# Expert tile rounds written out, two FFN groups behind the expert stage, two under the last scatter with the tile table

### Which function is being tuned?

```python
x = x + xattn(layernorm(x), ctx, ctx, w, u)      # two-directional RWKV over the 64 tokens of a row
xn = layernorm(x).reshape(-1, 128)               # 8192 tokens, D = 128
ys = geglu(xn @ Ws1 + bs1) @ Ws2 + bs2           # the FFN that all tokens pass, hidden 256
logits = (xn @ Wr + br) / 1.5                    # 12 experts
top_val, top_idx = top_k(logits, 2)
w = softmax(top_val)
yr = sum over the two experts e of w_e * (geglu(xn @ We1[e] + be1[e]) @ We2[e] + be2[e])   # hidden 384
out = x + ys + yr
```

### What was edited?

The tables lose the two columns that a loop round needed, and the tile body is emitted five times in Python on every engine; the counters `passed` with their increments go. The tiles' inputs lie in other buffers: eight in `hid`, seven behind the first 4H columns of `ct`, where the turned rows of groups 6 and 7 stay. The FFN of groups 0 to 3 accompanies groups 4 to 7 of the routing, groups 4 and 5 follow the last of them behind the counts, and groups 6 and 7 go to the third block. The experts' weights go two by two, 10 and 11 issued behind the fillings (`pad` rows behind each expert's region). The helpers of the FFN are unchanged, only moved so that both blocks can call them.

```diff
+        txT = [a[:, n * S:(n + 1) * S].bitcast(F16).rearrange("p (l n) -> p l n", l=2)
+               for a, m in ((hidw, 8), (ctw[:, 4 * H:], W - 8)) for n in range(m)]
...
-            return {4: (0, 1), 5: (2, 3), 6: (4, 5), 7: (6, 7), 8: (8, 9, 10, 11)}.get(g, ())
+            return tuple(range(2 * (g - HALF), 2 * (g - HALF) + 2))
...
-            return {4: (0,), 5: (1,), 6: (2, 3), 7: (4, 5), 8: (6, 7)}[g]
+            return {4: (0,), 5: (1,), 6: (2,), 7: (3, 4, 5)}[g]
+
+        LATE = (6, 7)
... SyncE, behind the fillings
+                for e in experts(NG + 1):
+                    weights(e)
... ScalarE and VectorE, behind the loop over the groups
-                    weights(experts(g)[2:])
+                weights(experts(NG))
+                weights(experts(NG + 1))
... VectorE
-                    if g == NG:
+                    if g == NG - 1:
                         table()
                     for n in more:
                         for h in range(2):
                             for f in range(KS):
-                                geglu(n, h, f)
+                                geglu(dve, n, h, f)
+                        if n == ffns(NG - 1)[-1]:
+                            spread()
                         for h in range(2):
-                            addffn(n, h)
+                            addffn(dve, n, h)
... TensorE
+                    if g == NG - 1:
+                        count()
                     for n in more:
-                        ups(n, 0)
-                        ups(n, 1)
-                        down(n, 0)
-                        down(n, 1)
+                        ups(pe, n, 0)
+                        ups(pe, n, 1)
+                        if n == ffns(NG - 1)[-1]:
+                            turn()
+                        down(pe, n, 0)
+                        down(pe, n, 1)
... the tiles
-            round_of(0, True, False)
-            round_of(1, False, False)
-            with eng.Fori(2, NT // W - 1) as i:
-                round_of(i, False, False)
-            round_of(NT // W - 1, False, True)
+            which = {}
+            for i in range(NT // W):
                 if kind == PE:
-                    which = {-1: entry(i, W), -2: entry(i, W + 1)}
+                    which = {c - W: which[c] for c in which if c >= W - 2}
                 for c in range(W):
                     which[c] = entry(i, c)
-                    body(i, c, which, first, last)
+                    body(i, c, which, i == 0, i == NT // W - 1)
... the third block
+            @block.tensor
+            def _(pe):
+                for n in LATE:
+                    ups(pe, n, 0)
+                    ups(pe, n, 1)
+                    down(pe, n, 0)
+                    down(pe, n, 1)
+
+            @block.scalar
+            def _(act):
+                for n in LATE:
+                    for h in range(2):
+                        for f in range(KS):
+                            gelu(act, n, h, f)
+
             @block.vector
             def _(dve):
-                for g in range(NG):
+                def total(g):
...
                     dve.wait_ge(y_in[g], 16)
+                    if g in LATE:
+                        dve.wait_ge(acc_done, 2 * g + 2)
...
+                for n in LATE:
+                    for h in range(2):
+                        for f in range(KS):
+                            geglu(dve, n, h, f)
+                        if h:
+                            total(n - LATE[0])
+                    for h in range(2):
+                        addffn(dve, n, h)
+                for g in range(len(LATE), NG):
+                    total(g)
```

More of the change, by code:

```diff
@@ L99, in xattn_ffn_kernel @@
         tileno = sb("tileno", [P, 1], F32)
-        tileE = sb("tileE", [1, NT // W, W + 2], I32)
-        tileR = sb("tileR", [1, NT // W, W + 2], I32)
+        tileE = sb("tileE", [1, NT // W, W], I32)
+        tileR = sb("tileR", [1, NT // W, W], I32)
         padat = sb("padat", [1, E], I32)
@@ L152, in xattn_ffn_kernel @@
         ctw = ct[:, :, :].rearrange("p t c -> p (t c)")
-        txT = ctw[:, 0:W * S].bitcast(F16).rearrange("p (s l n) -> p s l n", s=W, l=2)
-        tmeta = ctw[:, W * S:W * S + W * 4].rearrange("p (s h r) -> p s h r", s=W, h=2)
+        txT = [a[:, n * S:(n + 1) * S].bitcast(F16).rearrange("p (l n) -> p l n", l=2)
+               for a, m in ((hidw, 8), (ctw[:, 4 * H:], W - 8)) for n in range(m)]
+        at = 4 * H + (W - 8) * S
+        tmeta = ctw[:, at:at + W * 4].rearrange("p (s h r) -> p s h r", s=W, h=2)
         tgl = xn[:, :, :].rearrange("p j c -> p (j c)")[:, 0:KR * S].rearrange("p (k n) -> p k n", k=KR)
@@ L183, in xattn_ffn_kernel @@
         p_ty = p_y
-        passed = sem("passed")
         wu_in = sem("wu_in")
@@ L274, in grp @@
             return 2 * i + c
-        def alone(eng):
-            eng.sem_inc(passed, 1)
         def experts(g):
-            return {4: (0, 1), 5: (2, 3), 6: (4, 5), 7: (6, 7), 8: (8, 9, 10, 11)}.get(g, ())
+            return tuple(range(2 * (g - HALF), 2 * (g - HALF) + 2))
         def chain(g):
@@ L289, in ffns, with gelu @@
         def ffns(g):
-            return {4: (0,), 5: (1,), 6: (2, 3), 7: (4, 5), 8: (6, 7)}[g]
+            return {4: (0,), 5: (1,), 6: (2,), 7: (3, 4, 5)}[g]
+        LATE = (6, 7)
+        def gelu(act, g, h, f):
+            n = 4 * g + 2 * h + f
+            act.wait_ge(upg_done, n + 1)
+            if n <= 1:
+                act.wait_ge(parts_out, 16)
+            else:
+                act.wait_ge(hid_done, n - 1)
+            nc.scalar.activation(gl[:, f, :], (p_g, p_ct)[f], ACT.Gelu, scale=DOWN,
+                                 bias=vcol[:, E * 2 * KR + KS + f:E * 2 * KR + KS + f + 1]).then_inc(gl_done, 1)
@@ new lines, in geglu, with addffn @@
+        def geglu(dve, g, h, f):
+            n = 4 * g + 2 * h + f
+            dve.wait_ge(upa_done, n + 1)
+            dve.wait_ge(gl_done, n + 1)
+            if g >= 1:
+                dve.wait_ge(yp_done, 2 * (g - 1) + h + 1)
+            nc.vector.scalar_tensor_tensor(hid[:, h, f, :], (p_a, p_num)[f], vup[:, E * 2 * KR + f:E * 2 * KR + f + 1],
+                                           gl[:, f, :], ALU.add, ALU.mult).then_inc(hid_done, 1)
+        def addffn(dve, g, h):
+            dve.wait_ge(yp_done, 2 * g + h + 1)
+            at = acc[:, g * J + h * JH:g * J + (h + 1) * JH, :].rearrange("p j c -> p (j c)")
+            nc.vector.scalar_tensor_tensor(at, (p_y, p_den)[h], DOWN, at, ALU.mult, ALU.add).then_inc(acc_done, 1)
@@ new lines, in up, with upg @@
+        def up(bank, off, g, h, f):
+            cols = slice(off + f * P, off + (f + 1) * P)
+            xh, xl = xTs[g % 4][:, h, 0, :], xTs[g % 4][:, h, 1, :]
+            nc.tensor.matmul(bank, s1h[:, cols], xh, start=True, stop=False)
+            nc.tensor.matmul(bank, s1h[:, cols], xl, start=False, stop=False)
+            return nc.tensor.matmul(bank, s1l[:, cols], xh, start=False, stop=True)
+        def upg(pe, g, h, f):
+            n = 4 * g + 2 * h + f
+            pe.wait_ge(xT_done, 2 * g + h + 1)
+            if n >= 2:
+                pe.wait_ge(gl_done, n - 1)
+            else:
+                pe.wait_ge(quo_done, 2 * HB)
+            up((p_g, p_ct)[f], HS, g, h, f).then_inc(upg_done, 1)
@@ new lines, in upa, with down @@
+        def upa(pe, g, h, f):
+            n = 4 * g + 2 * h + f
+            pe.wait_ge(xT_done, 2 * g + 2)
+            if n >= 2:
+                pe.wait_ge(hid_done, n - 1)
+            up((p_a, p_num)[f], 0, g, h, f).then_inc(upa_done, 1)
+        def down(pe, g, h):
+            pe.wait_ge(hid_done, 4 * g + 2 * h + 2)
+            if g >= 1:
+                pe.wait_ge(acc_done, 2 * g + h - 1)
+            else:
+                pe.wait_ge(parts_in, 16)
+            for j in range(JH):
+                to = (p_y, p_den)[h][:, j * P:(j + 1) * P]
+                for f in range(KS):
+                    nc.tensor.matmul(to, hid[:, h, f, j * P:(j + 1) * P], s2[:, f, :], start=(f == 0), stop=False)
+                ins = nc.tensor.matmul(to, ones[:, :], b2s[:, E * C:(E + 1) * C], start=False, stop=True)
+            ins.then_inc(yp_done, 1)
@@ L293, in pair, with ups @@
+        def ups(pe, n, h):
+            for f in range(KS):
+                upg(pe, n, h, f)
+                upa(pe, n, h, f)
         def pair(n):
@@ L572, in weigh @@
                     nc.scalar.activation(ediff[:, :], diff[:, :], ACT.Exp, scale=1.0 / TAU).then_inc(ediff_done, 1)
[L574 to L583, removed]
                 def weights(es):
@@ L651, in _ @@
                 normed(4)
-                for g in range(HALF, NG + 1):
+                for g in range(HALF, NG):
                     this, *more = ffns(g)
[L654 to L668, removed]
+                    high(g)
+                    nc.scalar.preload_act_table_set("gelu_and_others")
+                    gelu(act, this, 0, 0)
+                    gelu(act, this, 0, 1)
```

(109 more changed lines are left out.)

### What did one profiled run look like?

One profiled execution on the slowest core, in us unless ns is written; L12 is line 12 of the kernel. 1 busy time (PEld: TensorE's weight loads), 2 busy tenths in 40 slices (PEclk: granted clock), 3 DMA queues, 4 the chain that ended last, 5 costly groups with the idle time before them and its releaser, 6 DMA issues. The chain is left out here.

```text
span 610.0 us, 16193 instructions
## 1 busy us (share of the span) xinstructions
PE 440.9 (72%) x4814; PEld 355.6 (58%) x4815; DVE 424.4 (70%) x1106; ACT 317.1 (52%) x572; POOL 327.7 (54%) x322
## 2 busy tenths in 40 slices
PE   5688406566445778995599999999998999998000
PEld 2277305465324445663489889978876888996000
DVE  3779986577775666755378888877756777886092
ACT  3473557645256676641266666756654656664000
POOL 4522303777774777762026676666763666676100
PEclk9897757558669789997789999999998999999555
DMA  8940200222120554246244454534432333210299
GB/s 224 257 106 2 88 27 27 84 89 80 59 87 27 165 157 126 86 125 176 47 67 90 97 93 90 92 86 80 70 72 55 74 80 70 55 42 14 108 420 298
DMA packets 115706, 62.38 MB, mean 102 GB/s; under 512 B 67635, under 2 KB 108817, under 8 KB 114608
## 3 DMA queue, kind: packets, MB, share of 16 engines
q1 hardware_dynamic: 106736, 44.51, 29.7%
q0 software_dynamic: 8896, 16.94, 9.2%
HBM read 24.54 MB, written 24.28 MB: 80 GB/s over the span
## 5 line engine op out<-in xcount | busy, mean ns | idle before, releaser
L1432 POOL DMA_INDIRECT expert_out<-dens,ct x150 | 167.3, 1115 | 119.5 <-issue 73.9
L467 POOL DMA_INDIRECT sorted_rows<-rows,slot x128 | 129.5, 1011 | 71.8 <-issue 49.9
L1374 ACT ACTIVATE xn<-p_nd,vcol 128x256 f32<-128x256 f32 x150 | 69.9, 467 | 65.4 <-PE p_nd L1321 62.8
L1413 DVE SCALAR_TENSOR_TENSOR ex<-p_ga,vup,xn 128x256 f32<-128x256 f32 x150 | 72.1, 481 | 33.3 <-ACT xn L1374 20.8
L1337 PE MATMUL p_cy<-region,rows 128*128 x450 | 90.1, 223 | 0.0
L1338 PE MATMUL p_cy<-region,rows 128*128 x450 | 89.2, 220 | 0.0
L1336 PE MATMUL p_cy<-region,rows 128*128 x450 | 87.5, 222 | 1.9 <-DVE dens L1392 1.9
L1402 DVE SCALAR_TENSOR_TENSOR rows<-ex,rows 128x768 f16<-128x768 f32 x75 | 71.9, 958 | 14.9 <-ACT rows L1363 9.5
L1363 ACT ACTIVATE rows<-ex 128x768 f16<-128x768 f32 x75 | 63.1, 842 | 5.3 <-DVE ex L1413 3.2
L1121 PE MATMUL p_xT<-identh,rows 128*128 128x128 f16 x128 | 15.1, 291 | 55.2 <-DVE rows L817 50.4
L1374 ACT ACTIVATE xn<-p_cy,vcol 128x256 f32<-128x256 f32 x75 | 35.6, 475 | 35.8 <-PE p_cy L1321 33.6
(11 more groups left out here) (239 smaller groups left out, 1164.3 us busy)
## 6 DMA issues: line engine op xcount, KB each, us to landing
region<-expert_out SPq DMA_DIRECT2D x8, 1024.0 KB, 12.3
wst<-in_L_ffn_We_dram SPq DMA_DIRECT2D x12, 384.0 KB, 3.7
ct<-in_ctx_dram SPq DMA_DIRECT2D x8, 512.0 KB, 6.5
acc<-in_x_dram SPq DMA_DIRECT2D x8, 512.0 KB, 7.4
rows<-rows SPq DMA_DIRECT2D x8, 512.0 KB, 3.8
out_dram<-acc SPq DMA_DIRECT2D x8, 512.0 KB, 6.1
expert_out<-dens,ct POOLq DMA_INDIRECT x150
wst<-in_L_ffn_We_dram SPq DMA_DIRECT2D x12, 192.0 KB, 4.2
```

Source lines behind the costliest of these rows:

```text
L467: pool.indirect_dma_start(out=sorted_d, out_offset=bass.IndirectOffsetOnAxis(ap=slot[:, k, j, m:m + 1], axis=0), in_=rows[:, k, j, m, :], ...
L1374: nc.scalar.activation(tgl[:, k, :], p_tg[k][:, 0:S], ACT.Gelu, scale=DOWN, bias=vcol[:, bass.ds(e * (2 * KR) + KR + k, 1)]).then_inc(tgl_ ...
L1413: nc.vector.scalar_tensor_tensor(thid[:, c % R, k, :], p_ta[k][:, 0:S], vup[:, bass.ds(e * (2 * KR) + k, 1)], tgl[:, k, :], ALU.add, ALU.m ...
L1432: pool.indirect_dma_start(out=y_d, out_offset=bass.IndirectOffsetOnAxis(ap=tmeta[:, c, h, 1:2].bitcast(U32), axis=0), in_=tyo[:, c % R, h, ...
```

### What were the times without the change?

| | |
|---|---|
| median of 3 runs | 610.48 us (610.47 to 610.74) |
| profiled execution, its own time | 611.79 us |
| span of its trace | 610.0 us |
| mean granted TensorE clock | 0.853 |
| busy: TensorE, VectorE, ScalarE, GpSimd | 440.9, 424.4, 317.1, 327.7 us |
| first block | to about 300 us |
| 75 tiles | first matmul at 303.1, last scatter issued at 566.1 us |
| third block | first load issued at 574.0 us, to the end |

### What did the forecast say?

The prediction took TensorE to bound the tile stage and added three barrier-separated stages: 610.5 - 11.7 (before the tiles) - 10.6 (tiles) + 6 (after) = 594.2, called 595 us since some stop may stay; range 588 to 602.

### Faster or slower?

The edit saved 3.2% of the run time.

The changed kernel takes 590.80 us (median of 4 runs, 589.95 to 591.86), the kernel before 610.61 us beside it (4 runs). The ratio is 0.9676, 95% interval 0.9658 to 0.9694: 19.8 us less. The forecast was 595.0 us, range 588 to 602.

What follows compares the result with a forecast made beforehand.

Steps and rivals of the forecast that it cites:

- some stop that may stay: In the tile stage: some stop may remain, so the forecast says 595 us and not the summed 594.2.
- before the tiles: First block: two FFNs of about 9.5 us no longer hold the weights back; last split at 287.5, gain 11.7 us.
- the tile stage: Tiles: TensorE bounds it; 125 matmuls missing in the looped rounds, at 11.8 per us, give a gain of 10.6 us.
- written out, these rounds should run as the others do: Tile rounds 2 and 3: written out, they regain round 1's matmul rate, 10.6 us less.
- The split of expert 9: First block: VectorE's split of expert 9's weights ends near 280 us, ahead of the loads for experts 10 and 11.
- the 287.5 that it took: First block's end: splits of experts 10 and 11, after loads of about 4 us and two splits of 1.3 us.
- The scatter's pause before group 7: First block: group 7's low half comes some 4 us sooner, so the scatter's 2 us pause should go.
- After the tiles: Final block: 8.8 us of added VectorE work, cold TensorE and FFN 7's wait lengthen it from 36 to 42 us, cost 6.
- The way to a slower kernel: TensorE at 1.2 GHz through the last FFNs, written-out rounds stopping for code and gaining nothing: 622 us; chance of slower 0.03.

### Why was the prediction right?

The change wrote out five rounds of expert tiles that had been partly a loop, moved the shared FFN of two groups behind the tiles, and put that of two others, the tile table and the fillings under the last scatter. The forecast was 595 us (610.5 - 11.7 - 10.6 + 6 = 594.2, and a little for some stop that may stay); measured were 590.8 us. Direction, stages and bound were right; the sizes were not. From barrier to barrier the traces give 7.0 us less before the tiles, 17.7 us less in their block and 4.9 us more behind it. The first miss, 4.7 us too hopeful, and the second, 7.1 us too cautious, partly offset each other; that the total came within 4.2 us of the forecast is in part luck.

The main cause is the tile stage. With the tiles' part of the change alone the kernel took 591.7 us, 17.9 us less than before: nearly all of the 19.8 us. The forecast for it was 10.6 us, from the matmuls that were missing in the looped rounds against a written-out round of the kernel before. For the loop itself that was right: rounds 2 and 3 took 108.2 us, and two written-out rounds of the kernel before 98.3, 9.9 us less. With the loop back on all engines, and what goes with it, the changed kernel took 13.8 us more.

What failed is the step "written out, these rounds should run as the others do". They do, but the others became faster too, and the forecast put that at nothing. It took the written-out round before, 49.2 us, as the best that a round can be, while this round carried two costs of the loop's form:

- A semaphore increment ahead of each gelu, on ScalarE, and of each pair of scatters, on GpSimd. Put back alone, they made a round 1 us longer and the kernel 3.8 us.
- Two table entries more for TensorE to read at each round's head. In a kernel that kept them and had no increments, the first weight load of each round from round 1 on waited 0.7 to 1.0 us, a round took 48.0 us, and the kernel 2.0 us more.

Without both a round takes 47.1 us, and TensorE is busy in all of rounds 1 to 3. By the tiles' own times the stage took 18.9 us less: 9.9 us are the loop, 9.0 us are the form, in all five rounds.

What the loop cost is shown too. On TensorE alone, with the table reads, it took 11.5 us more than the changed kernel: nearly every looped tile started its first weight load 0.2 to 0.3 us late for TensorE's own queue (3.4 us a tile in place of 3.1). Its waits compare with values worked out from the loop's counter there, and with constants in straight code, and the queue held 130 register instructions more in 30 tiles. That this is the reason is inferred; the lateness is measured. TensorE's jump back itself made no long stop: the wait there was 1.8 us, against 1.4 us where the loop began.

On the other engines the loop took 6.0 us more, mostly one stop of VectorE, 4.3 us, at the jump back. In the three kernels with a loop on VectorE nothing of its queue ran for 2.9 to 3.8 us behind the branch, while behind every other engine's branch back the next instruction came within 0.4 us. The Trainium skill, "Runtime: NRT & Kernel Launch", section "Instruction fetch mechanics", says that fetch runs ahead only in sequence, and that a taken branch to code outside the two resident blocks must load it first. By that rule a jump back can stop an engine and straight code does not, however long. The traces agree: with the loop on the other engines three packets of instructions begin 0.6 to 1.2 us behind VectorE's branch, and no step is over 3.6 us in the 75 written-out tiles of the changed kernel. That these packets are VectorE's isn't shown, nor why VectorE alone was stopped; its loop executes 278 instructions a pass, ScalarE's 244, SyncE's 108 and TensorE's 1,519.

Before the tiles, 11.7 us were forecast and 7.0 came (last split of expert weights at 292.2 and not 299.2). Of these the kernel with only its tiles changed shows 2.6 us as well (first load of the tiles at 297.7 and not 300.2), though nothing that differs lies ahead of the point where it is already 2.7 us earlier (group 7's low half at 242.3 and not 245.0). So these 2.6 us are no effect of the change; 4.5 us are left for the moved FFNs in this execution, and 4.1 to 6.3 us in the other five kernels that have them moved. Two steps failed, and a sum.

- The split of expert 9 was to end near 280 us. ScalarE had its halves ready at 278.9, but VectorE's splits of experts 8 and 9 stood behind the last add of FFN 5, at 281.4, and ran from 282.0 to 284.6, 4.6 us later than forecast. The loads for 10 and 11 were issued at 283.4 and 284.7, and ScalarE could begin on them at 287.1 and 289.6, so that VectorE's splits ended at 289.7 and 292.2. That is the miss.
- By its own terms the forecast gives 286.6 us there (280, a load of 4 and two splits of 1.3) and not the 287.5 that it took. That hid 0.9 us of the miss.
- The scatter's pause before group 7 was to go once its routing came sooner. The routing came (low half at 239.5, against 245.0 and 242.3 with group 3's FFN ahead of it), and the pause stayed, 1.9 us. The reading was wrong: before and after the change the pause lies behind the first of group 7's 16 scatters and not ahead of it (2.25 us, from 258.7 us on, in the kernel before), so the routing can't have been what it waited for. What it is stays open.

After the tiles, 6 us more were forecast and 4.9 measured (36.0 to 40.9 us). TensorE started at 1.2 GHz and was granted 2.4 GHz after 5.6 us of the block, the FFNs took 23 us, and VectorE's adds then ran without a pause, 2.4 us a group, to 586.5. The last block took back what the first one gained. The moved FFNs net 1.8 us by the ratios, which the intervals don't tell from nothing.

The way to a slower kernel that the forecast named, a TensorE that stays at 1.2 GHz for both FFNs and written-out rounds that stop for code, came in neither part. Its price, 622 us, left out the 6 us that the forecast itself charged for the last block.

### What carries over to other kernels?

Where one engine bounds a stage, compare its rate in looped and written-out rounds, and then ask whether the written-out rounds too still pay for the loop's form: the increments and the extra reads that only the loop needs. Here they were as much as the loop itself, 9.0 and 9.9 us. On the engine that bounds the stage the loop cost in every tile, and on the others mostly by one stop of VectorE at the jump back. Work moved from in front of a stage to behind it gains only what isn't on the end's own chain: here VectorE, which the FFNs joined, was on the last chain in both places.

### What did the runs show of the hardware?

- A jump back of a loop over 15 tiles stops VectorE for 4.3 us (4.6 to 5.7 us idle with the loop on all engines), once per jump. TensorE, ScalarE, GpSimd and SyncE go on within 0.4 us of their own branches back.
- Increments of a semaphore by ScalarE and GpSimd lengthened a round of 15 tiles by 1 us on an engine, TensorE, that doesn't run them; with GpSimd's alone the round took 47.6 us, 0.3 us more than without.
- Two reads of a table entry at the head of a round of TensorE cost 0.7 to 1.0 us, once a round.
- A loop of one pass leaves straight code: 15,651 instructions executed, 28 more than with no loop, where two real passes make 16,177.
- The same stretch of the first block came 2.7 us apart in the profiled executions of two kernels that are equal up to there (242.3 and 245.0 us); a difference of two traces below that needs a second run before it is explained.
